# A mixture of experts over a convolution: where VectorE takes the statistics of the second batch norm

**Profile.** How to read it: one execution, slowest core, us unless ns; L and a number is a source line. 1 busy time by engine, 2 the same in 40 slices (tenths; PEclk the granted TensorE clock), 3 DMA queues, 4 the chain that set the end, 5 groups by cost and what they waited for, 6 DMA issues and landing times.

```text
span 1323.0 us, 18136 instructions; the slowest of 8 cores (1304.8 to 1323.0 us)
## 1 busy us (share of the span) xinstructions
PE 1019.7 (77%) x6344; PEld 743.5 (56%) x6344; DVE 1032.9 (78%) x2060; ACT 715.9 (54%) x744; POOL 585.4 (44%) x532
## 2 busy tenths in 40 slices
PE   3677767666676766666669999989999999989065
PEld 1223323222333322332259999979999889989033
DVE  7777777677777777777848888898888888788997
ACT  3456555555655555655545665545665455655024
POOL 7778877778888777887800000000000000000567
PEclk9888888888988898998879999999999999999578
DMA  6999999999999999999868888856666655554538
GB/s 170 327 304 309 322 310 303 289 304 313 320 319 318 305 317 313 316 328 304 315 209 264 267 271 272 270 171 209 230 207 212 216 184 195 197 181 128 219 103 334
DMA packets 110361, 345.44 MB, mean 261 GB/s; under 512 B 35712, under 2 KB 55360, under 8 KB 102080
## 3 DMA queue, kind: packets, MB, share of 16 engines
q1 hardware_dynamic: 97616, 338.66, 77.7%
q0 software_dynamic: 8192, 4.81, 1.8%
q10 hardware_dynamic: 4464, 0.83, 0.3%
HBM read 228.56 MB, written 115.61 MB: 260 GB/s over the span
## 4 chain that ended last, share of the span: by engine, by line
PE 42%; DMA 32%; DVE 9%; POOL 8%; issue 3%; ACT 2%; POOLq 2%; SPq 2%; ACTq 0%; DVEq 0%
PE psum L479 32%; DMA taps_x_kept_then_mixture<-in_x 31%; PE psum L447 9%; POOL taps_x_kept_then_mixture L527 5%; DVE stats L753 2%; POOLq L154 2%; DVE taps_x_kept_then_mixture L776 1%; POOL taps_x_kept_then_mixture L552 1%; POOL ept_and_stats_then_x_own L552 1%; DVE q_norm L767 1%; POOL n_conv_then_y_then_x_own L552 1%; DVE taps_x_kept_then_mixture L782 1%; ACT n_conv_then_y_then_x_own L600 1%; DMA n_conv_then_y_then_x_own<-conv_scratch 1%; ACT n_conv_then_y_then_x_own L581 1%
## 5 line engine op out<-in xcount | busy, mean ns | idle before, releaser
L447 PE MATMUL psum<-taps_x_kept_then_mixture 128*64 128x392 f32 x2048 | 435.0, 575 | 206.3 <-POOL taps_x_kept_then_mixture L527 124.5
L479 PE MATMUL psum<-xperts_projection_linear,n_conv_then_y_then_x_own 128*128 128x196 f32 x3136 | 527.3, 331 | 23.4 <-ACT n_conv_then_y_then_x_own L600 23.4
L479 PEld LDWEIGHTS psum<-xperts_projection_linear,n_conv_then_y_then_x_own 128*128 128x128 f32 x3136 | 522.5, 191 | 27.9 <-ACT n_conv_then_y_then_x_own L600 23.4
L447 PEld LDWEIGHTS psum<-taps_x_kept_then_mixture 128*64 128x64 f32 x2048 | 185.2, 155 | 415.2 <-issue 331.4
L527 POOL COPY taps_x_kept_then_mixture<-taps_x_kept_then_mixture 16x1344 f32<-16x1344 f32 x128 | 323.8, 2529 | 123.2 <-DMA taps_x_kept_then_mixture<-in_x 122.3
L667 DVE COPY taps_x_kept_then_mixture<-taps_x_kept_then_mixture 32x2688 f32<-32x2688 f32 x128 | 202.8, 1585 | 150.2 <-DMA taps_x_kept_then_mixture<-in_x 149.9
L552 POOL TENSOR_TENSOR ept_and_stats_then_x_own<-ept_and_stats_then_x_own,affine 128x1568 f32<-128x1568 f32 x4 | 38.2, 9575 | 584.9 <-DVE affine L730 572.2
L561 ACT ACTIVATE taps_x_kept_then_mixture<-taps_x_kept_then_mixture 16x1344 f32<-16x1344 f32 x128 | 169.1, 1321 | 200.6 <-DMA taps_x_kept_then_mixture<-in_x 200.5
L705 DVE BATCH_NORM_STATS2 ept_and_stats_then_x_own<-n_conv_then_y_then_x_own 128x6 f32<-128x392 f32 x512 | 252.4, 556 | 10.3 <-ACT n_conv_then_y_then_x_own L581 6.3
L600 ACT ACTIVATE n_conv_then_y_then_x_own<-n_conv_then_y_then_x_own,affine 128x1024 f32<-128x1024 f32 (+1 forms) x198 | 231.9, 1218 | 6.5 <-DMA n_conv_then_y_then_x_own<-conv_scratch 6.5
L581 ACT ACTIVATE n_conv_then_y_then_x_own<-psum 128x1568 f32<-128x1568 f32 x128 | 188.8, 1475 | 54.2 <-PE psum L447 45.9
(11 more groups left out here) (109 smaller groups left out, 460.6 us busy)
## 6 DMA issues: line engine op xcount, KB each, us to landing
taps_x_kept_then_mixture<-in_x SPq DMA_DIRECT2D x128, 784.0 KB, 13.6
conv_scratch<-n_conv_then_y_then_x_own SPq DMA_DIRECT2D x128, 688.0 KB, 13.5
n_conv_then_y_then_x_own<-conv_scratch SPq DMA_DIRECT2D x85, 1024.0 KB, 6.3
out<-taps_x_kept_then_mixture SPq DMA_DIRECT2D x16, 784.0 KB, 5.0
n_conv_then_y_then_x_own<-conv_of_last_columns SPq DMA_DIRECT2D x12, 1024.0 KB, 5.4
conv_of_last_columns<-taps_x_kept_then_mixture SPq DMA_DIRECT2D x11, 768.0 KB, 8.8
ept_and_stats_then_x_own<-in_x_own SPq DMA_DIRECT2D x7, 784.0 KB, 6.7
taps_x_kept_then_mixture<-in_x POOLq DMA_DIRECT2D x256, 18.0 KB, 6.6
```

What stands on the lines that cost most here:

```text
L447: done = nc.tensor.matmul(psum[p % 2][h * POS:(h + 1) * POS, j * BANK:j * BANK + SUB], taps_at[:, block % 2, 2 * (p % BLOCK_PAIRS) + h, :] ...
L479: done = nc.tensor.matmul(unit_psum(u)[:, t, 0:COLUMNS], y[:, u % CV_SLOTS, g, t * P:(t + 1) * P], weights[:, g, :], start=g == 0, stop=g ...
```

**Old kernel.**

| what | value |
|---|---|
| time, median of 3 runs | 1326.24 us (1323.84 to 1327.62) |
| the profiled execution: its own time, its span | 1324.84 us, 1323.0 us |
| spans of the 8 cores | 1304.8 to 1323.0 us |
| busy over the span: TensorE, VectorE, ScalarE, GpSimd | 77%, 78%, 54%, 44% |
| core 4, 900 to 1000 us: TensorE busy, matmul instructions, granted clock | 100.00 us, 605, 1.00 |
| same stretch: VectorE, ScalarE busy, share of DMA | 80.85 us, 60.02 us, 0.66 |
| core 4, 862 to 890 us (28 us, behind the first block): TensorE, VectorE busy | 23.24 us, 25.38 us |
| core 4, the last unit: end of its matmuls, end of its squares | 1222.57 us, 1223.21 us |

**Reference program.**

```python
y = relu(batchnorm(depthwise_conv3x3(x)))                       # 256 channels, 32 x 56 x 56 pixels
q = proj_w @ y + proj_b                                         # 64 numbers a pixel
dist2 = |q|^2 + |p_e|^2 - 2 q.p_e                               # to 4 prototypes
weights = softmax(-|gamma| * dist2, axis=experts)
mixed = sum_e weights_e * (expert_w_e @ y)
out = relu(batchnorm(mixed) + x)                                # mean and variance over all pixels
```

**Modification.** Blocks of statistics end at other units. One statistic a unit is issued between the subtraction of the nearest distance and the wait for the exponential; from unit 84 on one more follows the products, from unit 93 on two more. The Newton step of both normalisations has one operation fewer, the copy of the mean is made while TensorE forms the variance, and a semaphore count is split for it.

```diff
-BLOCK_ENDS = [33, 65, 86, 95, UNITS]
-MEASURED_PER_UNIT = 4
+BLOCK_ENDS = [33, 65, 84, 93, UNITS]
...
-            nc.tensor.matmul(psum[1][:, 0:G], mv1[:, :, 0], half_col[:, :], start=True, stop=True)
+            nc.tensor.matmul(psum[1][:, 0:G], mv1[:, :, 0], half_col[:, :], start=True, stop=True).then_inc(averages, 1)
...
-                step(nc.vector.tensor_tensor(newton, newton, var_eps, ALU.mult))
-                step(nc.vector.tensor_scalar(newton, newton, -0.5, 1.5, ALU.mult, ALU.add))
-                step(nc.vector.tensor_tensor(inverse, inverse, newton, ALU.mult))
+                step(nc.vector.scalar_tensor_tensor(newton, newton, -0.5, var_eps, ALU.mult, ALU.mult))
+                step(nc.vector.scalar_tensor_tensor(inverse, newton, 1.5, inverse, ALU.add, ALU.mult))
...
             step(nc.vector.tensor_copy(mean1[:, :], psum[1][:, 0:G]))
+            dve.wait_ge(averages, 3)
...
                 nc.vector.tensor_tensor(beyond[:, 0:n], dist[:, 0:n], by_tile(nearest), ALU.subtract).then_inc(beyond_ready, 1)
+                if u in BLOCK_ENDS:
+                    to_measure += [(BLOCK_ENDS.index(u), k) for k in range(OWN // 2)]
+                measure(1)
                 dve.wait_ge(exp_ready, u + 1)
...
-                if u in BLOCK_ENDS:
-                    to_measure += [(BLOCK_ENDS.index(u), k) for k in range(OWN // 2)]
-                measure(MEASURED_PER_UNIT)
+                measure((u >= BLOCK_ENDS[2]) + (u >= BLOCK_ENDS[3]))
...
-            dve.wait_ge(averages, 3)
+            dve.wait_ge(averages, 4)
+            about_mean(2, off2[:, :], off2_sq[:, :], spread2[:, :], mv2, psum[0][:, 0:OWN])
             step(nc.vector.tensor_copy(mean2[:, :], psum[0][:, 0:OWN]))
-            about_mean(2, off2[:, :], off2_sq[:, :], spread2[:, :], mv2, mean2[:, :])
-            dve.wait_ge(averages, 4)
+            dve.wait_ge(averages, 5)
```

More of the change, by code:

```diff
@@ L783, in _ @@
                 step(nc.vector.tensor_tensor(mixture[:, TILE_FROM[u]:TILE_FROM[u + 1], :], prod[:, 0:n, 0], prod[:, 0:n, 1], ALU.add))
+            assert not to_measure
             to_measure += [(len(blocks) - 1, k) for k in range(OWN // 2)]
```

**Effect.** Run time went down by 1.6%.

| | time |
|---|---|
| changed kernel, median of 6 runs | 1305.27 us (lowest 1300.11) |
| kernel before, the same runs | 1329.97 us |
| ratio, 95% interval | 0.9838 (0.9803 to 0.9873) |

1326.24 us x 0.9838 = 1304.8 us: 21.5 us less, with an interval of 16.8 to 26.1 us. The medians of six take in runs in which one die was at a lower clock; the ratio leaves these out. The trace is of core 6, the slowest, with a span of 1304.1 us in an execution of 1305.88 us.

What follows compares the result with a forecast made beforehand. TensorE was taken to set the second stage's pace, stalled by VectorE's bursts. Savings of 16.3, 1.4 and 0.9 us sum to 18.6 us; with 0.6 us left for leftovers the forecast was 1308 us, between 1303 and 1313.

Steps and rivals of the forecast that it cites:

- leftovers: Allowance of 0.6 us for small leftovers, set against the summed saving of 18.6 us.
- the tail: End of second stage: last unit's 1.0 us backlog and 0.93 us burst go, last statistics grow; -1.4 us.
- the normalisations: Both normalisations: one small operation leaves the chain, the mean's copy moves under a matmul; together about -0.9 us.
- The stall: Second stage: TensorE's twelve waits for y at block ends, 16.3 us, of which nearly all should go.
- 4.75 us for a unit without statistics: Second stage: VectorE's time for a unit, 7.21 us less 2.46 us of statistics, under TensorE's 5.29 us.
- a statistic in the exponential's wait: One statistic of about 0.62 us where VectorE idles 0.39 us; net cost 0.23 us, making 4.98 us a unit.
- all blocks stay under TensorE's pace: Units with statistics take 4.98 us, 5.1 us in the third block, 5.2 us in the fourth, under 5.29 us.
- the closing stage only shifts: The stage after the second normalisation was to start at another time, with no saving of its own.
- The way to the other side: Rival: exponential and gates path as tight as TensorE, each spread statistic stalls it, 29 us; 1337 us; slower 0.02.

**Why the prediction was right, and where a term was off.**

The forecast was 1308 us (1303 to 1313), from a saving of 18.6 us and 0.6 us of leftovers. The measured ratio to the kernel before, 0.9838, makes it 1304.8 us, 21.5 us less. Direction and mechanism held, but four sizes were off: what a wait costs, how much slack VectorE has, the tail, and the normalisations. The first made the saving too small by 3.2 us and the last two too large by 0.8 us; the slack was smaller than forecast and still enough. That the saving came out only 2.4 us too small is in part luck, as these errors point in opposite directions.

The main cause is shown. Before, VectorE took four statistics in each of four units at a block's end and then needed 7.21 us for a unit that TensorE does in 5.31 us. VectorE was late with the exponential's input (ScalarE idled 4.15 us for it in such a unit, 1.59 us in others), ScalarE with the next y, and TensorE waited. With one to three statistics a unit, and one of them in time that VectorE spent waiting for the exponential, the time that TensorE loses in the later part of the second stage (against 6.05 matmul records a microsecond) fell from 20.8 to 1.35 us. With bursts of four behind the products put back alone, it was 21.0 us again and the kernel took 1.0003 (0.9963 to 1.0043) of the time before.

**The stall was taken as 16.3 us; it was 19.5 us.** The forecast added up the idle time that the list of waits gives. But a wait costs more than its idle time. Rows of the kernel before, core 4, idle time in brackets, with the exponential and the y that the second wait was for:

```profile
870.05 5.57 PE L479 MATMUL psum<-xperts_projection_linear,n_conv_then_y_then_x_own 128*128 128x196 f32 x32 [1.47 <-ACT n_conv_then_y_then_x_own L600]
...
874.63 0.32 ACT L614 ACTIVATE exps<-distance_beyond_nearest,gamma_signs 128x32 f32<-128x32 f32 x1 [4.15 <-DVE distance_beyond_nearest L771]
874.86 2.36 ACT L600 ACTIVATE n_conv_then_y_then_x_own<-n_conv_then_y_then_x_own,affine 128x1024 f32<-128x1024 f32 x2
...
877.27 5.57 PE L479 MATMUL psum<-xperts_projection_linear,n_conv_then_y_then_x_own 128*128 128x196 f32 x32 [1.64 <-ACT n_conv_then_y_then_x_own L600]
```

After a wait the 32 matmuls of a unit take 5.57 us instead of 5.31, so a wait of 1.64 us loses 1.90 us; 12 x 0.26 = 3.1 us, against 19.5 - 16.3 = 3.2 us found. Of the 0.26 us, 0.10 is the first record, 0.43 us long instead of 0.33, and 0.16 is the end of the last record, which in a stream is covered by the next one. The forecast had the better figure in its own numbers: the difference of its two periods, 7.21 - 5.29 = 1.92 us a unit, and not 1.64. The Trainium skill, "TensorE: Matmul & The Clock Gate", section "Step-by-step: what each phase is for", says that a stream of matmuls hides the drain of one under the fill of the next, and that a single one cannot. The trace agrees in kind: a restart shows as extra busy time. That page's section "Single matmul latency" puts the constant part of a single warm bf16 matmul at 166 ns, which would make an estimated 2.0 us of twelve restarts; the trace has 0.26 us each, and it decides.

**VectorE was taken to need 4.75 us for a unit without statistics; it needs 4.96.** The forecast took the 2.46 us of four statistics off a burst unit's 7.21. The kernel before, core 4, shows the last burst unit and the unit behind it, in which VectorE is still late and waits for nothing but the exponential:

```profile
882.89 1.23 DVE L776 TENSOR_TENSOR taps_x_kept_then_mixture<-psum,gates 128x1024 f32<-128x1024 f32 x1
884.03 2.46 DVE L753 BATCH_NORM_STATS2 stats<-taps_x_kept_then_mixture 128x6 f32<-128x512 f32 x4
886.41 0.68 DVE L782 TENSOR_TENSOR taps_x_kept_then_mixture<-taps_x_kept_then_mixture 128x512 f32<-128x512 f32 x1
...
887.58 0.19 DVE L765 TENSOR_TENSOR distances<-psum,constant_of_distance 128x32 f32<-128x32 f32 x1
...
890.10 1.22 DVE L776 TENSOR_TENSOR taps_x_kept_then_mixture<-psum,gates 128x1024 f32<-128x1024 f32 x1
891.36 0.69 DVE L782 TENSOR_TENSOR taps_x_kept_then_mixture<-taps_x_kept_then_mixture 128x512 f32<-128x512 f32 x1
...
892.54 0.19 DVE L765 TENSOR_TENSOR distances<-psum,constant_of_distance 128x32 f32<-128x32 f32 x1
```

The unit takes 892.54 - 887.58 = 4.96 us. From products to sum it is 1.26 us without statistics and 3.52 us with four, so the four add 2.26 us and not 2.46: the first starts before the products end, and the sum before the last statistic ends. The slack under TensorE's pace was thus 0.35 us a unit and not 0.54.

**That a statistic in the exponential's wait costs little** held. The forecast had 0.23 us net of 0.62; the trace has 0.15 us. Its claim that all blocks stay under TensorE's pace held too, by less than forecast: VectorE still idles 0.25, 0.12 and 0.08 us a unit with one, two and three statistics. Without any statistics in the first four blocks TensorE lost 1.8 us, no less than with them.

**That both parts, the spreading and the place, are needed** was in the forecast only as a sum that fits. The runs size them. Spreading alone, with everything behind the products, left 7.45 us lost: a unit with one statistic then takes 5.44 us on VectorE. The place alone, with four a unit, left 16.05 us. So from 20.8 us spreading takes about 13 to 15 us and the place 5 to 6 us.

**The tail was taken as 1.4 us shorter; without the normalisation it is 1.1 us.** The lateness of the last unit fell by 0.92 us as foreseen, and the wider last statistics cost 0.53 us as foreseen. The 0.93 us of statistics behind the last products was not all gain, for the same reason as above: from products to sum 1.99 us became 1.25 us, 0.74 us less.

**The two normalisations were to give 0.9 us; they give 0.4.** The second became 0.38 us shorter, from aggregation to its last step (7.36 to 6.98 us). The first became 0.33 us shorter too (4.86 to 4.53 us from its aggregation), but that buys nothing on the slowest core. There ScalarE then waits for the first load of the stored convolution, in both kernels:

```profile
675.02 1.09 ACT L600 ACTIVATE n_conv_then_y_then_x_own<-n_conv_then_y_then_x_own,affine 128x256 f32<-128x256 f32 x2 [2.46 <-DMA n_conv_then_y_then_x_own<-conv_scratch]
```

```profile
676.40 1.09 ACT L599 ACTIVATE n_conv_then_y_then_x_own<-n_conv_then_y_then_x_own,affine 128x256 f32<-128x256 f32 x2 [3.12 <-DMA n_conv_then_y_then_x_own<-conv_scratch]
```

The first row is of before (normalisation done at 674.14 us), the second of after (674.66 us). The load was the later one on six of the eight cores before and on all eight after. The forecast read this chain without asking what else its end waits for.

**That the closing stage only shifts** was right: 83.7 us before and after.

**The way to the other side,** that the path through exponential and gates is as tight as TensorE and each statistic stalls it, 1337 us, did not happen with one statistic there. It does exist: with four a unit in that place TensorE waited twelve times, 12.1 us in all, for the products.

Summed: 19.5 us in TensorE's pace, 1.5 us in the tail, 21.0 us together. The time's own interval, 16.8 to 26.1 us, is too wide to test this sum. The two profiled executions differ by 19.0 us, since the stage began 1.0 us later and lost 1.1 us more in its first 170 us; the cause of these is open.

**What to carry to other kernels.**

Side work of an engine that has slack is free only if each period keeps it under the pace of the engine that sets it; a burst is paid almost in full, since the cushion between periods is small (0.4 us here), so spread it to the slack of a period and put the first piece where the engine waits anyway. Price a stall by the difference of the two periods, not by the idle time in the list of waits, which leaves out the restart. Read an engine's own period where it is late and nothing else holds it, not by taking the durations of the side work off a longer period, since neighbouring operations overlap. When a helper operation leaves a chain, look for what else the end of that chain waits for before counting it.

**What the runs showed of the hardware.**

A restart of TensorE after a wait costs 0.26 us over the idle time, as longer busy time of the next 32 matmul records (5.57 us for 5.31). Matmul busy can read 100.00 us of 100 while the engine is held back: at units of 5.44 us instead of 5.31 it did so, and only the count of records, 598 instead of 605, and the weight loads' 98.59 us showed it. A batch-norm statistic over 512 elements has a duration of 0.69 us, but four in a row take 2.46 us. One placed between the products and their sum delays the sum by 0.48 us (1.74 us instead of 1.26), and one placed between a subtraction and the sum of the exponential, where VectorE idles for 0.39 us otherwise, delays that sum by 0.15 us only.
